# Two tile tables for the routed feed-forward part: 42 full tiles fixed from the first 24 sequences, the last sequences sorted between the first tiles

## Chip, core and metric

The kernel runs on one core of one Trainium2 chip. The metric is the device time of one execution in microseconds; the time before is the median of three runs. One further execution was profiled, and all rows come from it.

## The reference

It is one transformer block with adaptive normalisation over x of (32, 256, 128), float32:

```python
mod = (_silu(L0_c) @ L0_wmod).reshape(32, 6, 1, -1)
h = _layernorm(x) * (1 + ca) + sa
x = x + ga * attention(h)           # 16 heads of 64, rms norm, causal mask, softmax over the queries
h = _layernorm(x) * (1 + cb) + sb
x = x + gb * ffn(h)
# ffn, for every token: sigmoid scores of 32 experts in 4 groups of 8; the 2 best groups;
# the 6 best experts in them, weights normalised * 0.2; each silu(h @ w_gate) * (h @ w_up) @ w_down, 64 wide;
# plus a shared expert, plus 0.1 * one of 16 anchors, 32 wide, chosen by the best expert
```

## The kernel before

Five engines run in order, each with an instruction list of its own, and meet at semaphores.

**Attention** takes the 32 sequences one after the other (`sequence(b, par)`), each in four quads u = 0 to 3 of two head pairs; its code is written out, without a loop. TensorE does the scores (`scores`, L1387), the projections for later quads (`three`, L425 to L427), `project_out` and `attend` (L1402). DVE masks scores and takes minima (L1676), and splits z (`z_low`, L1662); ScalarE takes exponentials; POOL scales v (`scale_v`, vn, L1192).

**Routing** of a sequence s is spread over the quads of the next ones: `modulate2` (POOL) makes the feed-forward input; `input_transposes` and `logits` (TensorE), `input_out` and `logits_out` (ScalarE, an Exp) make the scores; then POOL and DVE in turn: `one_more`, `sigmoids`, `selection`, `sort_groups`, `group_scores`, `group_ranks`, `mask_groups`, `group_codes`, `largest`, `wants`, `pick`, `sums_of_picks`, `weigh`. The pair of groups a token takes is one of six buckets. `places_in` and `places_out` count how many tokens of its bucket come before a token; `scatter_ids` (POOL, two indirect DMAs, L630) writes its number to that place of its bucket in DRAM. SyncE stores the token's record (`rows_store`, `weights_store`).

After the last sequence, the routing of sequences 29, 30 and 31 is finished, each function at the end of each engine's list. Then `totals` counts the buckets, and `chunk_table` (DVE, L648 to L677, a chain of small instructions, each waiting for the one before) makes from the counts a table of 69 tiles of 128 tokens: each belongs to one bucket, and so to two groups of weights.

**Feed-forward** goes by tiles, `tile(c, slot, n)`. The first three are written out, the other 66 are a hardware loop of 11 rounds of six (`each_tile`). POOL gathers a tile's ids (L699), two tiles ahead the records (L704), and scatters the results (L710); in the loop a wait of POOL carries a small `spare` instruction (`alone`, L398). TensorE multiplies gate, up and anchors for two groups (L425 to L427), turns the hidden values of the tile before (L777) and the input of the next (L782), and does the down projection of the tile before (L789, 22 instructions). ScalarE takes Silu; DVE the products (L895, L899), `input_low` (L890) and the result (L926, L928).

The order on an engine is written by hand. The end of TensorE's list between attention and tiles is:

```python
transpose_att(pe, last_b, pQ[0])
...
input_transposes(pe, NB - 2, 0)
logits(pe, NB - 2)
places_in(pe, NB - 3, 1)
...
totals(pe)
ffn_tensor(pe)
```

Of the kernel before, what the change touches and what calls it, by code (L numbers as in the profile page):

```python
# [23 lines left out]
def adaln_block_kernel(nc, x, W_qkv, b_qkv, W_o, b_o, gate_w, gate_bias, w_gate, w_up, w_down,  # L24
# [23 lines left out]
    LIST = NTL + 3  # L48
    RECORD = 2 * D + RW + D
# [8 lines left out]
    with ExitStack() as ctx:  # L58
# [63 lines left out]
        rT = sb("rT", [P, S])  # L122
        sig = sb("sig", [P, KT, E])
# [30 lines left out]
        multiples = sb("multiples", [P, NTILE])  # L154
        tiles_of = sb("tiles_of", [P, BUCKETS])
        ends = sb("ends", [P, BUCKETS])
# [46 lines left out]
        steps_of = sb("steps_of", [P, BUCKETS, NTILE])  # L203
        past = sb("past", [P, LIST, BUCKETS])
        bucket = sb("bucket", [P, LIST])
        work = sb("work", [P, 2, LIST])

# [85 lines left out]
        total_ps = sem("total_ps")  # L293
        table_step = sem("table_step")
# [117 lines left out]
        pRT, pRL = banks[2], banks[0]  # L412
# [56 lines left out]
        def input_transposes(pe, s, par):  # L469
            pe.wait_ge(hrow_step, s * MODULATE_STEPS + MODULATE_STEPS)  # L470
            for k in range(KT):
                ins = pe.transpose(pRT[:, k * P:(k + 1) * P], hrow[:, par, k, :], ident[:])
            ins.then_inc(xT_ps, 1)

        def input_out(act, s):
            act.wait_ge(xT_ps, s + 1)
            act.activation(rT[:], pRT[:, 0:S], ACT.Copy).then_inc(rT_done, 1)

        def logits(pe, s):
            pe.wait_ge(rT_done, s + 1)  # L480
            for k in range(KT):
                ins = pe.matmul(pRL[:, k * E:(k + 1) * E], rT[:, k * P:(k + 1) * P], gwT[:], start=True, stop=True)
            ins.then_inc(logit_ps, 1)

        def logits_out(act, s):
            act.wait_ge(logit_ps, s + 1)
            act.activation(sig[:].rearrange("p k e -> p (k e)"), pRL[:, 0:KT * E], ACT.Exp, scale=-1.0).then_inc(exp_done, 1)

        def one_more(pool, s):
            pool.wait_ge(exp_done, s + 1)  # L490
            pool.tensor_tensor(den[:], sig[:], ones[:, 0:KT * E].rearrange("p (k e) -> p k e", k=KT), ALU.add).then_inc(den_done, 1)
# [107 lines left out]
        def places_in(pe, s, par):  # L599
            pe.wait_ge(code_step, s * CODE_STEPS + CODE_STEPS)  # L600
            pe.matmul(pRT[:, 0:KT * BUCKETS], sooner[:], onehot[:].rearrange("p k n -> p (k n)"), start=True, stop=False)
            pe.matmul(pRT[:, 0:KT * BUCKETS], ones_h[:], before[:, par].rearrange("p k n -> p (k n)"), start=False,
                      stop=True).then_inc(place_ps, 1)

        def places_out(act, s):
            act.wait_ge(place_ps, s + 1)
            act.activation(ahead[:].rearrange("p k n -> p (k n)"), pRT[:, 0:KT * BUCKETS], ACT.Copy).then_inc(ahead_done, 1)
# [1191 lines left out]
```

## Time and profile before

| what | value |
|---|---|
| median of 3 runs | 1476.49 us (1476.26 to 1477.34) |
| profiled execution, own time | 1480.29 us |
| its span, first to last instruction | 1478.6 us |
| mean granted clock of TensorE | 0.976 of full |
| busy: TensorE, DVE, ScalarE, POOL | 93%, 74%, 66%, 64% |

The span is about 1.7 us less than the execution's own time, which includes what lies around it. A busy share is a mean over the whole span, so the stages have to be read one by one. In rows of a timeline the bracket is the engine's idle time before the instruction and what ended it.

### The profile page before, as it was taken

How to read it: one execution, taken by the hardware profiler on the slowest of the kernel's cores; microseconds unless marked ns; L12 is line 12 of the kernel's file. 1: busy time of each engine (PE TensorE's matmuls, PEld its weight loads, DVE VectorE, ACT ScalarE, POOL GpSimd, SP SyncE). 2: the span in 40 equal slices, each digit the busy share in tenths (PEclk: the TensorE clock that was granted, in tenths of full speed). 3: DMA queues.
4: the chain of work that ended last, by engine and by line, in shares of the span. 5: the costliest groups of instructions: out<-in, count | busy, mean ns of one | idle time of the engine just before them, and what ended most of it. 6: DMA issues, size and time to landing. Idle time of an engine off the chain costs nothing.

```text
span 1478.6 us, 39006 instructions
## 1 busy us (share of the span) xinstructions
PE 1380.3 (93%) x11021; PEld 1182.6 (80%) x11022; DVE 1097.6 (74%) x4893; ACT 970.0 (66%) x3360; POOL 944.3 (64%) x2059
## 2 busy tenths in 40 slices
PE   6999999999999999999999982499999999999998
PEld 4787877777878787777787771499999999999998
DVE  4778888888888888888888874466666666666665
ACT  3998888889888888898888880133333333333333
POOL 2757677677776776777767757355555555555554
PEclk9999999999999999999999995699999999999999
DMA  7510110111101111111010101111111111111110
GB/s 184 141 28 21 38 28 24 42 23 38 28 23 43 22 24 42 23 38 28 23 43 23 31 24 26 26 40 30 37 32 37 37 39 39 27 37 39 37 37 9
DMA packets 76364, 55.86 MB, mean 38 GB/s; under 512 B 32735, under 2 KB 69954, under 8 KB 76224
## 3 DMA queue, kind: packets, MB, share of 16 engines
q1 hardware_dynamic: 65120, 35.75, 9.4%
q0 software_dynamic: 11104, 18.44, 4.7%
q8 instruction: 64, 1.05, 0.4%
q14 instruction: 76, 0.62, 0.4%
HBM read 37.00 MB, written 19.03 MB: 38 GB/s over the span
## 4 chain that ended last, share of the span: by engine, by line
PE 47%; POOL 31%; DVE 8%; issue 7%; ACT 5%; DMA 1%; POOLq 0%; another core or an unknown queue 0%; SPq 0%; DVEq 0%
PE bank L789 11%; PE bank L425 8%; PE bank L426 7%; PE bank L427 7%; POOL vn L1192 6%; PE bank L777 6%; DVE s_sb L1676 5%; POOL token_ids L630 4%; PE bank L1402 4%; ACT s_sb L1557 3%; PE bank L1387 3%; POOL rstd L449 1%; POOL hmod L1177 1%; POOL hmul L465 1%; POOL rstd L1169 1%
## 5 line engine op out<-in xcount | busy, mean ns | idle before, releaser
L1557 ACT ACTIVATE s_sb<-s_sb,smin 128x256 f32<-128x256 f32 (+1 forms) x1024 | 454.2, 454 | 96.6 <-DVE smin L1676 96.4
L1676 DVE CUSTOM_DVE_ANT_0 s_sb<-bank,causal 128x256 f32<-128x256 f32 (+1 forms) x1024 | 293.6, 353 | 16.9 <-PE bank L1387 15.4
L1192 POOL TENSOR_TENSOR vn<-v_sb,rz 128x256 f32<-128x256 f32 x256 | 159.1, 622 | 170.7 <-DVE rz L1667 169.9
L854 ACT ACTIVATE act_sb<-bank 128x512 f32<-128x512 f32 x138 | 82.6, 599 | 217.4 <-PE bank L427 217.4
L1387 PE MATMUL bank<-qk_sb 64*128 64x256 f32 (+1 forms) x2048 | 202.1, 337 | 2.2 <-DVE v_sb L1658 2.2
L1557 ACT ACTIVATION_READ_ACCUMULATOR s_sb<-s_sb,smin 128x1 f32 x1024 | 202.9, 198 | 0.0
L1402 PE MATMUL bank<-s_sb,vn 128*64 128x256 f32 (+1 forms) x2048 | 196.2, 334 | 0.8 <-POOL vn L1192 0.8
L1387 PEld LDWEIGHTS bank<-qk_sb 64*128 64x128 f32 x2048 | 166.2, 187 | 36.3 <-issue 21.9
L425 PE MATMUL bank<-wgu_hi,hT_hi 128*128 (+1 forms) x483 | 182.3, 377 | 2.6 <-DVE hT_lo L890 2.6
L789 PE MATMUL bank<-wd,hidT 128*128 (+1 forms) x1518 | 180.8, 275 | 0.0
L789 PEld LDWEIGHTS bank<-wd,hidT 128*128 128x128 f32 x1518 | 174.9, 192 | 0.0
L1402 PEld LDWEIGHTS bank<-s_sb,vn 128*64 128x64 f32 x2048 | 127.6, 137 | 56.3 <-issue 2.1
L398 POOL TENSOR_TENSOR spare<-ones 128x1 f32<-128x1 f32 x264 | 64.5, 244 | 169.3 <-DVE y_sb L928 160.9
L426 PE MATMUL bank<-wgu_lo,hT_hi 128*128 (+1 forms) x483 | 169.4, 351 | 0.0
L427 PE MATMUL bank<-wgu_hi,hT_lo 128*128 (+1 forms) x483 | 168.4, 349 | 0.0
L895 DVE TENSOR_TENSOR prod_sb<-bank,act_sb 128x512 f32<-128x512 f32 x138 | 95.5, 692 | 94.2 <-PE bank L427 94.2
L425 PE MATMUL bank<-nT_hi,wqk_hi 128*128 128x256 f32 x512 | 157.8, 308 | 1.1 <-DVE nT_lo L1650 1.1
L427 PE MATMUL bank<-nT_hi,wqk_lo 128*128 128x256 f32 x512 | 144.2, 282 | 0.0
L426 PE MATMUL bank<-nT_lo,wqk_hi 128*128 128x256 f32 x512 | 143.7, 281 | 0.0
L859 ACT ACTIVATE hidT<-bank 128x512 f32<-128x512 f32 (+1 forms) x138 | 75.1, 544 | 74.0 <-PE bank L777 65.2
L1547 ACT ACTIVATE qk_sb<-bank,nbq 128x256 f32<-128x256 f32 x256 | 118.1, 461 | 2.8 <-PE bank L427 2.8
L1548 ACT ACTIVATE qk_sb<-bank,bqkv 128x256 f32<-128x256 f32 x256 | 119.2, 466 | 0.0
(231 smaller groups left out, 3381.4 us busy)
## 6 DMA issues: line engine op xcount, KB each, us to landing
mod_bc<-mod_table SPq DMA_DIRECT2D x32, 192.0 KB, 3.1
mod_bc<-mod_rows SPq DMA_DIRECT2D x32, 128.0 KB, 3.2
token_rows<-hrow SPq DMA_DIRECT2D x32, 128.0 KB, 2.6
token_rows<-x_all SPq DMA_DIRECT2D x32, 128.0 KB, 2.5
token_rows<-mod_bc SPq DMA_DIRECT2D x32, 128.0 KB, 2.7
stage<-in_L_attn_W_qkv_dram SPq DMA_DIRECT2D x1, 1536.0 KB, 8.2
token_rows<-cw SPq DMA_DIRECT2D x32, 48.0 KB, 1.7
ids_sb<-token_ids,place_sb POOLq DMA_INDIRECT x72, 2.7
```

The lines of the kernel that those rows point to most:

```text
L425: pe.matmul(dst, lhs_hi, rhs_hi, start=start, stop=False)
L426: pe.matmul(dst, lhs_hi, rhs_lo, start=False, stop=False)
L427: return pe.matmul(dst, lhs_lo, rhs_hi, start=False, stop=stop)
L789: return pe.matmul(dst, hidT[:, n, :], w, start=start, stop=stop)
L895: dve.tensor_tensor(prod_sb[:, x], pU[x][:], act_sb[:, x], ALU.mult).then_inc(prod_done, 1)
L1192: pool.tensor_tensor(vn[:, j % 4].rearrange("p k (h d) -> p k h d", d=DH), v_sb[:, :, j * P:(j + 1) * P].rearrange("p k (h d) -> p k h d", ...
L1387: ins = pe.matmul(pS[j % 2 * 2 + h][:, cols], qk_sb[r, j % 2, 1, keys], qk_sb[r, j % 2, 0, k * P:S], start=True, stop=True)
L1402: ins = pe.matmul(pZ[h * DH:(h + 1) * DH, p * S + k * P:p * S + S], vn[:, j % 4, k, h * DH:(h + 1) * DH], src[:, 0:S] if k == 0 else src[: ...
L1547: act.activation(qk_sb[:, j % 2, 0], pQ[bank][:, 0:S], ACT.Identity, bias=nbq[:, j:j + 1])
L1548: act.activation(qk_sb[:, j % 2, 1], pQ[bank][:, S:2 * S], ACT.Identity, bias=bqkv[:, j, 1:2]).then_inc(qk_done, 1)
L1557: ins = act.activation(s_sb[:, n, cols], s_sb[:, n, cols], ACT.Exp, bias=smin[:, n, k:k + 1], scale=-1.0, accum_out=zsum[:, j % 4, k, h:h ...
L1676: ins = dve.tensor_tensor_reduce(s_sb[:, n, cols], pS[j % 2 * 2 + h][:, cols], causal[:, cols], 1.0, 3e38, ALU.add, ALU.min, smin[:, n, k: ...
```

## The change

Counting 24 sequences is enough to say which bucket the first 42 tiles belong to, if only full tiles are taken: 24 x 256 tokens, less at most 127 left over in each of six buckets, are over 42 x 128. So there are two tables. Table one (tiles 0 to 41) is made on DVE in six parts, `table_part(dve, 0, ...)`, at the ends of quads 1 and 3 of sequences 28, 29 and 30, from totals taken by TensorE and ScalarE in sequence 27. In sequence 31, POOL gathers the ids of three tiles (quad 1) and the records of two (quad 2): `first_gathers`. Table two (tiles 42 on) is made in tiles 16 to 21.

The routing of sequences 29 to 31 leaves the ends of the lists and comes into the first tiles, by a `routing(c)` in each engine's `tile`, at its end on DVE and POOL, ahead of the down projection on TensorE, and at the start of the next tile on ScalarE. In it:

- TensorE: input transposes of sequence 30 in tile 0, of 31 in tile 4; both logits in tile 5; places of 29, 30, 31 in tiles 3, 10, 14; totals in 14. In the next tile, `shared_up` waits until ScalarE has taken the result.
- ScalarE: the copies of these, one tile later, and one Exp for both logits (from tile 5).
- DVE: tile 0 `stats(31)`, `sort_groups(29)`; 1 `group_ranks(29)`; 2 `largest(29)`; 3 `pick`, `sums_of_picks(29)`; 6 `sigmoids(30)`; 7 to 9 sort, ranks, largest of 30; 10 pick and sums of 30 and `sigmoids(31)`; 11 to 14 the same of 31; 16 to 21 table two.
- POOL: tiles 0 to 5 sequence 29 (`scatter_ids` in 5), with `center(31)` in 1 and `modulate2(31)` in 3; 6 to 12 sequence 30; 10 to 16 sequence 31, `scatter_ids` in 12 and 16.

The results of TensorE's routing lie in an unused half of bank 7. `rT` and `sig` become double. All 69 tiles are written out, so `alone` adds no instruction.

The core of the diff:

```diff
+    COUNTED = 24
+    FULL = (COUNTED * S - BUCKETS * (P - 1)) // P
...
+            first, n = ((0, FULL), (FULL, LIST - FULL))[phase]
...
+            if part == 0:
+                dve.wait_ge(totals_out_done, phase + 1)
+                then(dve.tensor_tensor(counts[:], totals_sb[:], place0[:], ALU.subtract))
+                then(dve.tensor_tensor(steps_of, rowwise(multiples[:]).broadcast_to([P, BUCKETS, NTILE]),
+                                       row(counts[:]).broadcast_to([P, BUCKETS, NTILE]), ALU.is_lt if phase else ALU.is_le))
+                then(dve.tensor_reduce(tiles_of[:], steps_of, AX_X, ALU.add))
+                if phase:
+                    then(dve.tensor_tensor(tiles_of[:], tiles_of[:], used[:, 0:BUCKETS], ALU.subtract))
+                else:
+                    then(dve.tensor_scalar(tiles_of[:], tiles_of[:], -1.0, None, ALU.add))
+            elif part == 1:
+                then(dve.tensor_copy(now[:, PAD:], tiles_of[:]))
+                for step in (1, 2, 4):
+                    then(dve.tensor_tensor(other[:, PAD:], now[:, PAD:], now[:, PAD - step:PAD - step + BUCKETS], ALU.add))
+                    now, other = other, now
+            elif part == 2:
+                now = ends[:, 1]
+                then(dve.tensor_tensor(grid, row(tile_no).broadcast_to(whole), rowwise(now[:, PAD:]).broadcast_to(whole), ALU.is_ge))
+                then(dve.tensor_reduce(in_bucket, grid, AX_X, ALU.add))
+                if phase:
+                    then(dve.tensor_tensor(delta[:], used[:, 1:BUCKETS + 1], used[:, 0:BUCKETS], ALU.subtract))
+                    then(dve.tensor_tensor(delta[:], delta[:], tiles_of[:], ALU.subtract))
+                else:
+                    then(dve.tensor_scalar(delta[:], tiles_of[:], -1.0, None, ALU.mult))
+                    then(dve.tensor_scalar(capped[:], now[:, PAD - 1:], float(FULL), None, ALU.min))
...
+            elif part == 4:
+                then(dve.tensor_scalar(w0, w0, float(P), None, ALU.mult))
+                then(dve.tensor_scalar(w1, in_bucket, float(REGION), None, ALU.mult))
...
+            else:
+                then(dve.tensor_scalar(w1, in_bucket, 2.5, None, ALU.is_ge))
+                then(dve.tensor_tensor(w0, w0, w1, ALU.add))
...
+                dve.tensor_copy(table[:, 0, cols], w0).then_inc(table_made, 1)
...
         def each_tile(eng, body):
-            for c in range(3):
-                body(c, c, 0)
-            with eng.Fori(0, (NTL - 3) // RING) as i:
-                for k in range(RING):
-                    body(i * RING + (3 + k), (3 + k) % RING, i if k < 3 else i + 1)
+            for c in range(NTL):
+                body(c, c % RING, c // RING)
...
+        def ids_gather(pool, c, slot):
+            pool.tensor_copy(place_sb[:, slot:slot + 1], rows_of[:, c:c + 1]).then_inc(place_sb_made, 1)
+            pool.wait_ge(place_sb_made, c + 1)
+            pool.indirect_dma_start(ids_sb[:, slot:slot + 1], None, ids_dram,
+                                    bass.IndirectOffsetOnAxis(ap=place_sb[:, slot:slot + 1], axis=0)).then_inc(ids_in[slot], 16)
+
+        def gather(pool, c, slot, n):
+            rows = (COUNTED if c < FULL else NB) * S
+            pool.wait_ge(ids_in[slot], n * 16 + 16)
+            pool.indirect_dma_start(rec[:, slot, :], None, rows_dram[0:rows, :],
+                                    bass.IndirectOffsetOnAxis(ap=ids_sb[:, slot:slot + 1], axis=0),
+                                    bounds_check=rows - 1, oob_is_err=False).then_inc(rec_in[slot], 16)
+
+        def first_gathers(pool, step):
+            if step == 0:
+                for par in range(2):
+                    pool.wait_ge(ids_out[par], COUNTED * 16)
+                pool.wait_ge(table_made, 1)
+                for c in range(3):
+                    ids_gather(pool, c, c)
+            else:
+                pool.wait_ge(rows_out, COUNTED * 48)
+                for par in range(2):
+                    pool.wait_ge(weights_out[par], COUNTED * 8)
+                pool.wait_ge(rec_cleared, 1)
+                for c in range(2):
+                    gather(pool, c, c, 0)
...
             def tile(c, slot, n):
                 if not below(c, 2):
                     scatter(c - 2, (slot - 2) % RING)
                 if not below(c, 3):
-                    alone(pool, out_done[(slot + 3) % RING], n * 16 + 16 if slot >= 3 else n * 16, 2)
-                ids_gather(c + 3, (slot + 3) % RING)
-                gather((slot + 2) % RING, n if slot < 4 else n + 1)
+                    pool.wait_ge(out_done[(slot + 3) % RING], n * 16 + 16 if slot >= 3 else n * 16)
+                if c + 3 == FULL:
+                    pool.wait_ge(table_made, 2)
+                    for par in range(2):
+                        pool.wait_ge(ids_out[par], NB * 16)
+                ids_gather(pool, c + 3, (slot + 3) % RING)
+                if c + 2 == FULL:
+                    pool.wait_ge(rows_out, NB * 48)
+                    for par in range(2):
+                        pool.wait_ge(weights_out[par], NB * 8)
+                gather(pool, c + 2, (slot + 2) % RING, n if slot < 4 else n + 1)
+                routing(c)
...
                 input_turn(c + 1, (slot + 1) % RING, n if slot < 5 else n + 1)
+                if c + 1 == FULL:
+                    pe.wait_ge(table_made, 2)
                 load_groups(c + 1, slot + 1)
+                pe.wait_ge(prod_done, c * 4 + 2)
+                routing(c)
                 if not below(c, 1):
                     ga, gb = groups(slot - 1)
-                    pe.wait_ge(prod_done, c * 4 + 2)
                     down(c - 1, ga, gb)
...
+                if c in (4, 5, 6, 11, 15):
+                    act.wait_ge(y_step, c - 1)
...
+            act.wait_ge(attT_ps, NB)
...
+                    if is_last(b) and u in (1, 2):
+                        first_gathers(pool, u - 1)
...
             pe.wait_ge(s_masked, NB * PAIRS * 2)
-            input_transposes(pe, NB - 2, 0)
-            logits(pe, NB - 2)
-            places_in(pe, NB - 3, 1)
...
+                    if u % 2 and COUNTED + 4 <= b < COUNTED + 4 + TABLE_PARTS // 2:
+                        table_part(dve, 0, (b - COUNTED - 4) * 2 + u // 2)
...
             z_low(NB * QUADS - 2)
-            sort_groups(dve, NB - 3)
             z_low(NB * QUADS - 1)
-            group_ranks(dve, NB - 3)
             residual(last_b, pQ[0])
-            stats(dve, NB - 1)
-            largest(dve, NB - 3)
```

## Rows read from the trace of the kernel before

**Rows 1.** Windows: start:end, length, then busy us (and instructions) of each engine, clock, DMA
```profile
808.49:835.27 26.78, 25.91 (x226) 21.20 (x225) 22.52 (x126) 23.43 (x90) 19.90 (x47) 1.00 0.10 25
910.00:920.00 10.00, 0.00 (x0) 0.00 (x0) 3.87 (x28) 0.00 (x0) 6.28 (x22) 0.50 0.03 5
980.00:1470.00 490.00, 490.00 (x3548) 454.83 (x3547) 332.67 (x775) 189.66 (x451) 265.15 (x513) 1.00 0.13 35
```

**Rows 2.** Chain of waits: start, us, what; end of attention, first tile, tiles
```profile
868.94 0.22 PE bank L472 x2
...
874.78 0.58 PE bank L482 x4
...
891.66 0.60 DVE zT_lo L1662
...
894.25 0.66 PE bank L1421 x2
...
940.25 0.49 PE bank L782
...
941.58 0.79 PE bank L425
...
1002.91 2.46 PE bank L789 x22
...
1079.02 2.46 PE bank L789 x22
```

**Rows 3.** Timeline of ScalarE, last z of sequence 31
```profile
890.28 0.60 ACT L1569 ACTIVATE zT_hi<-bank 128x512 fp32r<-128x512 f32 x1 [4.31 <-PE bank L1402]
```

**Rows 4.** Timeline of DVE, two of the 30 instructions of the table
```profile
925.04 0.61 DVE L656 TENSOR_TENSOR past<-iota_c,ends 128x432 f32<-128x432 f32 x1
...
930.07 0.20 DVE L671 TENSOR_SCALAR work<-bucket 128x72 f32<-128x72 f32 x1
```

**Rows 5.** Timeline of DVE, first masks of quads: 29 u=2, u=3; 30 u=0, u=3; 31 u=0
```profile
819.59 0.42 DVE L1676 CUSTOM_DVE_ANT_0 s_sb<-bank,causal 128x256 f32<-128x256 f32 x1 [0.23 <-PE bank L1387]
...
826.25 0.43 DVE L1676 CUSTOM_DVE_ANT_0 s_sb<-bank,causal 128x256 f32<-128x256 f32 x1 [0.28 <-PE bank L1387]
...
833.64 0.39 DVE L1676 CUSTOM_DVE_ANT_0 s_sb<-bank,causal 128x256 f32<-128x256 f32 x1
...
853.03 0.42 DVE L1676 CUSTOM_DVE_ANT_0 s_sb<-bank,causal 128x256 f32<-128x256 f32 x1 [0.28 <-PE bank L1387]
...
859.71 0.43 DVE L1676 CUSTOM_DVE_ANT_0 s_sb<-bank,causal 128x256 f32<-128x256 f32 x1
```

**Rows 6.** Timeline of TensorE, `project_out` in quad 0 of sequence 30
```profile
836.58 0.38 PE L425 MATMUL bank<-zT_hi,woT_hi 128*128 128x256 f32 x1 [0.75 <-DVE zT_lo L1662]
```

**Rows 7.** Timelines of POOL and TensorE: sequence 31, and the first gathers
```profile
870.75 0.29 POOL L596 TENSOR_TENSOR cw<-wpick,wscale 128x64 f32<-128x64 f32 x1
872.34 0.61 POOL L1192 TENSOR_TENSOR vn<-v_sb,rz 128x256 f32<-128x256 f32 x1 [1.29 <-DVE rz L1667]
...
874.84 0.20 POOL L552 TENSOR_TENSOR before<-before,onehot 128x6 f16<-128x6 f16 x1
...
875.20 0.17 PE L601 MATMUL bank<-onehot,sooner 128*128 128x12 f16 x1
...
931.93 0.19 POOL L697 COPY place_sb<-rows_of 128x1 uint32<-128x1 uint32 x1 [4.84 <-DVE table L677]
...
935.64 0.96 POOL L699 DMA_INDIRECT ids_sb<-token_ids,place_sb  x1 [0.27 <-DMA ids_sb<-token_ids,place_sb]
```

**Rows 8.** Timeline of ScalarE, the only change of function set near the tiles
```profile
941.06 1.28 ACT L854 ACT_TABLE_LOAD   x1
```

**Rows 9.** Timeline of DVE and TensorE where one tile ends and the next begins
```profile
1003.92 0.28 DVE L890 TENSOR_TENSOR hT_lo<-bank,hT_hi 128x128 fp32r<-128x128 f32 x1
...
1005.10 0.19 PEld L425 LDWEIGHTS bank<-wgu_hi,hT_hi 128*128 128x128 f32 x1
...
1005.48 0.29 DVE L926 TENSOR_TENSOR y_sb<-bank,rec 128x128 f32<-128x128 f32 x1 [0.67 <-PE bank L789]
```

More of the change, by code:

```diff
@@ L631, in scatter_ids, with totals @@
                                         ids_u[:, par, k:k + 1], None).then_inc(ids_out[par], 16)
[L633 to L637 removed]
+        TOTALS = slice(KT * BUCKETS, KT * BUCKETS + BUCKETS)
+        def totals(pe, s, dst):
+            pe.matmul(dst[:, TOTALS], ones_h[:], before[:, s % 2, 0], start=True, stop=True).then_inc(total_ps, 1)
@@ L652, in chunk_table @@
-            then(dve.tensor_copy(ends[:, 0:1], tiles_of[:, 0:1]))
-            for n in range(1, BUCKETS):
-                then(dve.tensor_tensor(ends[:, n:n + 1], ends[:, n - 1:n], tiles_of[:, n:n + 1], ALU.add))
-            whole = [P, LIST, BUCKETS]
-            then(dve.tensor_tensor(past[:], row(iota_c[:]).broadcast_to(whole),
-                                   ends[:].rearrange("p (a n) -> p a n", a=1).broadcast_to(whole), ALU.is_ge))
-            then(dve.tensor_reduce(bucket[:], past[:], AX_X, ALU.add))
@@ L672, in chunk_table, with rowwise @@
[L672 to L686 removed]
+            def rowwise(v):
+                return v.rearrange("p (a n) -> p a n", a=1)
@@ L928, in result, with routing @@
                 dve.tensor_tensor(y_sb[:, slot, :], y_sb[:, slot, :], rec[:, slot, D:2 * D], ALU.add).then_inc(y_done, 1)
+            def routing(c):
+                if c == 0:
+                    stats(dve, NB - 1)
+                    sort_groups(dve, NB - 3)
+                elif c == 1:
+                    group_ranks(dve, NB - 3)
+                elif c == 2:
+                    largest(dve, NB - 3)
+                elif c == 3:
+                    pick(dve, NB - 3)
+                    sums_of_picks(dve, NB - 3)
+                elif c == 6:
+                    sigmoids(dve, NB - 2)
+                elif c == 7:
+                    sort_groups(dve, NB - 2)
+                elif c == 8:
+                    group_ranks(dve, NB - 2)
+                elif c == 9:
+                    largest(dve, NB - 2)
+                elif c == 10:
+                    pick(dve, NB - 2)
+                    sums_of_picks(dve, NB - 2)
+                    sigmoids(dve, NB - 1)
+                elif c == 11:
+                    sort_groups(dve, NB - 1)
+                elif c == 12:
+                    group_ranks(dve, NB - 1)
+                elif c == 13:
+                    largest(dve, NB - 1)
+                elif c == 14:
+                    pick(dve, NB - 1)
+                    sums_of_picks(dve, NB - 1)
+                elif 16 <= c < 16 + TABLE_PARTS:
+                    table_part(dve, 1, c - 16)
             def tile(c, slot, n):
                 ring = slot % 2
+                if c in (0, FULL):
+                    dve.wait_ge(table_made, 2 if c else 1)
                 ga, gb = groups_of(dve, c)
```

300 lines of the change are left out of this document (168 added, 132 removed).

## The prediction

> **What bounds the kernel now.** I read three views in this order: the busy table by windows, the chain of waits, and the timeline of each engine round the places that the diff touches. The windows show three stages. In attention TensorE is busy 25.91 us of a sequence of 26.78. In the feed-forward part it is busy all of the 490 us shown, and between the two there is a hole: from 910 to 920 us TensorE runs no matmul, at a granted clock of 0.50 [rows 1]. The chain of waits gives the ends of the hole. The last attention work is the transposes of L1421, 894.25 + 0.66 = 894.91 us; the first feed-forward transpose (L782) is at 940.25 and the first gate matmul at 941.58 [rows 2]. In the hole stand the routing of the last three sequences, the 30 DVE instructions of the table, and the first gathers. After it tiles come at one pace: the down projections start 76.11 us apart over ten tiles, 7.61 us each, TensorE after TensorE [rows 2].
>
> **The hole closes.** After the change the first five gathers no longer depend on the last sequences, so the first L782 can follow L1421 directly. From L782 to the first gate matmul is 1.33 us, and those steps (ScalarE's high part, DVE's low part) stay. One more thing goes: DVE holds the last `z_low` behind `sort_groups(NB-3)`, which waits for POOL. ScalarE finished its input at 890.28 + 0.60 = 890.88, yet it starts at 891.66 [rows 2, 3]; with about 0.15 us for the handover, 0.63 us are won. So the first gate matmul could be at 894.91 - 0.63 + 1.33 = 895.6 instead of 941.58: 46.0 us. Everything below is taken from that.
>
> **Table one, inside attention: 8.5 us.** Six parts go on DVE at the ends of quads 1 and 3 of sequences 28 to 30. The 432-wide instruction takes 0.61 us, a 72-wide one 0.20, with its wait about 0.24 [rows 4]. Interpolated (0.41 us over 360 elements), the 384-wide pair of part 0 takes 0.60 each and the 252-wide ones 0.43 with their wait. That gives 1.68 for part 0 (two wide, two small), 0.96 for part 1 (four small), 1.34 each for parts 2 and 3 (two of 252, two small), 1.44 for part 4 (six small) and 2.40 for part 5 (ten): 9.2 us. Is there cover? The mask of quad 2 starts after DVE was idle for just 0.23 us, that of quad 3 after 0.28, and that of the next sequence's quad 0 after no idle time [rows 5]. In quad 3 DVE sets the pace: in an ordinary sequence it lasts 833.64 - 826.25 = 7.39 us, in sequence 30, which has no `norm(b + 2)`, 859.71 - 853.03 = 6.68 [rows 5]: five instructions less, 0.71 us less. TensorE then waits 0.75 us for that `zT_lo` in each sequence [rows 6], and with 25.91 of 26.78 busy it can't catch up. So parts 1, 3 and 5 count in full (4.7), and parts 0, 2 and 4 in full but for 0.23 each (4.46 - 0.69 = 3.8): 8.5 us. The bounds are 0, if all were hidden, and 9.2.
>
> **First gathers, in sequence 31: 3.3 us.** `first_gathers(0)` comes on POOL behind `weigh` (ends 870.75 + 0.29 = 871.04). Three ids gathers with their copies took 931.93 to 935.64 + 0.96 = 936.60, 4.67 us. POOL's next idle time is 1.29 us, so it is 3.4 us late at the codes of sequence 28, which end at 874.84 + 0.20 = 875.04; TensorE takes them up at 875.20 in `places_in` [rows 7], in order, with the output projection, `attend` and the scores of quad 3 queued behind. Hence 3.3 us on TensorE, and through the scores on the masks, the exponentials and POOL's last `vn`. The two record gathers of step 1 stand in the slack which that delay makes: POOL's second `vn` of quad 3 waits for DVE, which waits for the late scores. If POOL were covered it would be 0; if step 1 counted too (two at no more than the 1.56 us of an ids gather), 6.4.
>
> **What moves into the tiles: 2.3 us.** On TensorE each instruction counts, as it has no idle time there. Two sequences' input transposes at 0.22, two logits at 0.58 [rows 2], three places and one total at about 0.1 to 0.15 each (the 0.17 of L601 [rows 7] overlaps its neighbours): 2.0 us. On ScalarE, one joint Exp among Silus: each change of function set is a table load of 1.28 us [rows 8]. One load can run in ScalarE's idle time at the end of a tile, and the Exp must wait for `y_step`; the second makes silu(0) of tile 6 later by at most its 1.28 us, where DVE's product has idle time before it and TensorE needs it only for the down projection. I take 0.3 us, bounds 0 and 2.6.
>
> The row agrees with the Trainium skill (ScalarE: Activation LUTs, What ACT_TABLE_LOAD costs) on the load itself; that section adds a drain of about as much again, 2.66 us per switch. By it, an estimate, two switches would be 5.3 us and the sum would be smaller by up to 2.7; no row here shows such a drain, since the load at 941.06 has nothing behind it that was ready.
>
> DVE gets the sorting of three sequences, one `stats` and table two, about 19 us over tiles 0 to 21, in lumps of at most 2.4 us (part 5, or pick, sums and sigmoids). It is busy 332.67 of 490 us, 5.17 of each 7.61 [rows 1], and idles 0.67 us in front of L926; its `hT_lo` is ready at 1003.92 + 0.28 = 1004.20, 0.90 us before TensorE takes it at 1005.10 [rows 9]. A lump of 2.4 us thus overruns these two by 0.8, and the idle times before its two products take that. I count 0; each of some five big lumps could cost 0.8, so 4 is the upper bound. POOL idles there too and loses the `spare` instructions of the loop form; its scatters and gathers run two tiles ahead. ScalarE's new waits for `y_step` end about when its first Silu can start anyway, and TensorE's new waits are for work issued a tile earlier. SyncE's stores wait off the path. The wait for table two stands at tile 39 on POOL, some 17 tiles after it is made.
>
> **The loop written out: 0.** Ten successive tile periods of 7.61 span at least one loop boundary, and none is seen in the pace [rows 2]. The Trainium skill (Runtime: NRT & Kernel Launch, Instruction fetch mechanics) says that a taken branch can break the sequential fetch of instructions, which is a reason for writing loops out. By that rule something would be gained at each of ten boundaries; the rows show nothing to gain.
>
> **Clock: 1.0 us.** TensorE's new pause of 3.3 us in sequence 31 may bring the half clock earlier than before. What follows it in the tail is less than a quad's work (25.91 / 4 = 6.5 us), since the next sequence's projections and values are missing; I estimate 4, so the cost is between 0 and 4; I take 1.0, as in the old tail the half clock covers part of it anyway. The first tiles start at the half clock before and would do so after; if they don't, up to 3 us come back.
>
> **Sum.** 46.0 - 8.5 - 3.3 - 2.3 - 1.0 = 30.9 us. The profiled execution had 1480.29 us, 1.7 more than its span of 1478.6, and 3.8 more than the median of 1476.49. So 1449.4 for it, and 1476.49 - 30.9 = 1445.6 for the median.
>
> **Rivals.**
> (a) As summed: 1445.6, own range 1440 to 1452. 0.60.
> (b) The new DVE and POOL work in attention is hidden: 46.0 - 2.3 = 43.7 gained, 1432.8. For it speaks that DVE is busy for only 22.52 us of a sequence's 26.78 [rows 1]; against it, the quad without `norm` and the wait of 0.75 us. 0.14.
> (c) The moved work lengthens the tiles: with DVE's 19 us on the path, 12 us gained, 1464.6. For it speaks that TensorE is in order and that `turn`, `shared_up` and the down projection each wait for DVE; against it, the 2.44 us that DVE has free in each tile. 0.13.
> (d) Slower: the 69 tiles written out are supplied more slowly than the loop of six. It decides from 30.9 / 69 = 0.45 us per tile on; at 0.7 the time is 1445.6 + 48.3 = 1493.9. Against it: attention is written out already and TensorE got 226 matmuls in 26.78 us, 8.4 per us, where the tiles need 3548 in 490, 7.2 per us [rows 1]. 0.04.
> (e) The change doesn't do what it says: table one or a gather comes so late that TensorE still waits. Each us late is one off; the first records are gathered about two quads before they are needed. Between 1452 and 1476: 0.09, most of it under 1460.
>
> **Range and chances.** (a), the upper half of (b) and the lower parts of (c) and (e) are in 1434 to 1458; about 0.1 lies under and 0.1 over. Within 0.2% (3 us, what a measurement of this kernel can tell) only a mixture of (c) and (e) would fall, 0.02; slower is (d), 0.04; faster 0.94.
>
> **What the profile would show.** The first L782 within 1 us of the last L1421 (the hole closed); attention's end some 11 us later than 894.9 (else (b)); sequences 28 to 30 longer by about 2.5, 2.5 and 3.6 us; a wait of about 3 us for `before` ahead of L601 in sequence 31; tiles at 7.61 us, with only tiles 0 to 14 longer by TensorE's own additions (else (c)), and the same pace from tile 22 on (else (d)); two table loads round tile 6. I am wrong if DVE had more cover in attention than the row of 0.23 us says, or if the tiles' pace changes, as 0.1 us in it makes 7 us.

## The result: 0.993 of the time before, a third of the gain forecast

| kernel | median | range | ratio to before, 95% interval |
|---|---|---|---|
| before | 1476.91 us (4 runs) | 1476.26 to 1478.78 | |
| changed | 1466.63 us (4 runs) | 1464.87 to 1468.99 | 0.993, 0.9917 to 0.9943 |

The change gained 10.3 us. The forecast was 30.9, and 1466.63 lies above its range.

The page of the changed kernel begins as follows (busy us, share of the span, instructions). TensorE's busy time is 7 us more than before (1380.3 us; most of it is the granted clock, as shown below), and its share has risen from 93% to 95%:

```profile
span 1464.8 us, 37274 instructions
...
PE 1387.4 (95%) x11022; PEld 1186.8 (81%) x11022; DVE 1098.2 (75%) x4926; ACT 973.1 (66%) x3363; POOL 910.2 (62%) x1797
```

The start of a profiled execution varies by 2 to 3 us, so I measure from a mark inside attention: the transposes L1598 (L1421 before) of one sequence, at 714.48 us before and 711.78 after. Where attention ends, the chain of waits of the changed kernel (start, us, what) now reads:

```profile
903.57 0.66 PE bank L1598 x2
904.23 0.73 issue
904.95 0.46 PE bank L920
906.31 0.79 PE bank L432
```

The first feed-forward transpose, L920, follows attention directly; before, it came 45.3 us behind [rows 2]. From the mark to the first gate matmul are 194.5 us, and before 227.1: 32.6 us gained, against 33.2 forecast for all terms up to there. From that matmul to the end of the span are 558.5 us, and before 537.0: 21.5 us lost, against 2.3 forecast. 32.6 - 21.5 = 11.1, which is the measured 10.3 within 0.8.

Of the 21.5, the last 46 tiles give none: they come 7.573 us apart, against 7.612 before, which is 1.7 us less. The wait for table two at tile 39 doesn't show. From the last L920 to the end of the span are 14.8 us instead of 11.7, which is 3.1 us more. All of it lies behind the last scatter: in both kernels its issue starts 8.4 us behind the start of that transpose, and then the span ends 6.4 us behind it instead of 3.2. In the trace POOL's closing drain lasts 6.02 us there instead of 2.88. What lengthens it is open; the written-out loop alone does not, as the kernel before with its loop written out has 2.87. The rest is in tiles 0 to 22: the 23 steps from one input transpose (L920, before L782) to the next sum to 196.7 us, before 176.6, so 20.2 us more. Step k ends with the transpose of tile k's input, which TensorE does in tile k - 1. DVE's `routing(c)`, at the end of tile c, delays the next tile, so it falls into step c + 2. In us:

| kernel | 5 | 7 | 8 | 12 | 13 | 14 | 16 | 18 | 19 | 20 | 21 | 22 | 23 |
|---|---|---|---|---|---|---|---|---|---|---|---|---|---|
| changed | 11.44 | 8.64 | 8.37 | 10.07 | 8.53 | 15.27 | 8.54 | 8.28 | 8.37 | 8.50 | 7.92 | 8.20 | 8.89 |

All other steps are between 7.1 and 7.8. The windows (start:end, length, busy us and instructions of each engine, clock, DMA) show it too. [rows 1] had TensorE busy all the time here:

```profile
980.00:1050.00 70.00, 61.49 (x427) 56.22 (x426) 44.20 (x138) 22.20 (x55) 37.19 (x68) 0.95 0.13 35
1000.00:1050.00 50.00, 42.46 (x288) 38.78 (x289) 30.13 (x91) 16.30 (x41) 26.91 (x49) 0.93 0.12 32
1100.00:1150.00 50.00, 50.00 (x366) 46.58 (x366) 34.48 (x82) 19.35 (x46) 25.21 (x28) 1.00 0.15 41
```

DVE is no busier in the bad windows than in the good one: 30.13 of 50 us against 34.48. A full engine would look different.

The clock column shows a second loss. In steps 5 and 14 TensorE's granted clock fell. In step 14 it stood for 5.09 us, and when it went on the clock was at the lower of its two levels, 1.2 of 2.4 GHz, as the third row shows:

```profile
934.84:946.28 11.44, 9.53 (x59) 8.46 (x58) 7.32 (x25) 2.91 (x9) 6.87 (x11) 0.85 0.12 33
1012.46:1027.73 15.27, 10.18 (x57) 9.09 (x56) 6.30 (x18) 3.18 (x8) 9.64 (x18) 0.78 0.09 24
1022.50:1027.00 4.50, 4.41 (x15) 3.83 (x16) 2.44 (x6) 0.82 (x2) 2.75 (x4) 0.50 0.04 15
```

The price can be read from the same two steps at the full clock. In the version with fills below, whose first tiles are the same, step 5 has the same pause (1.89 us, here 1.91) and takes 9.83 us. In the version with the other order on POOL, TensorE is busy for 7.85 us of step 14. The two rows:

```profile
936.40:946.23 9.83, 7.94 (x60) 7.20 (x59) 7.10 (x25) 2.92 (x9) 5.57 (x10) 1.00 0.13 38
```

```profile
1010.94:1019.61 8.67, 7.85 (x58) 7.08 (x56) 5.84 (x18) 3.06 (x8) 6.89 (x14) 1.00 0.12 35
```

So the lower clock cost 1.6 us in step 5 and 2.3 in step 14, some 4 us. The larger part is standing: over the 23 steps TensorE is idle for 16.6 us, and before for 2.6.

The table of waits from 895 to 1102 us, tiles 0 to 23, names who stood for whom (sum, times, longest; PEld are TensorE's weight loads, which wait beside its matmuls, so the two don't add up):

```profile
DVE y_sb L1088 <- issue: 16.6, 15, 1.4
...
PEld bank L432 <- DVE y_sb L1088: 14.4, 9, 5.3
ACT ahead L618 <- DVE y_sb L1088: 11.6, 2, 5.9
...
PE bank L432 <- DVE y_sb L1088: 7.6, 5, 5.1
```

L1088 is the first half of `result(c - 2)`. TensorE's `shared_up` waits for it (`y_step`), and so does ScalarE in the tiles where it takes a routing result. The worst place is tile 13; its timeline (start, us, engine, line, operation, and in the bracket the idle time before and what ended it):

```profile
1014.07 0.68 DVE L1061 TENSOR_TENSOR hid<-prod_sb,rec 128x512 f32<-128x512 f32 x1
...
1016.90 0.60 PE L915 MATMUL bank<-ident,hid 128*128 128x128 f32 x4
...
1019.98 0.21 POOL L523 TENSOR_TENSOR gscore<-sorted 128x8 f32<-128x8 f32 x1
1020.23 0.19 DVE L532 TENSOR_TENSOR ge<-gscore 128x32 f32<-128x32 f32 x1 [5.48 <-POOL gscore L523]
...
1020.90 0.19 DVE L539 TENSOR_REDUCE rank<-gt 128x8 f32<-128x32 f32 x1
1022.25 0.29 DVE L1088 TENSOR_TENSOR y_sb<-bank,rec 128x128 f32<-128x128 f32 x1 [1.16 <-issue]
...
1022.59 0.47 PE L432 MATMUL bank<-wgu_hi,hT_hi 128*128 128x128 f32 x1 [5.09 <-DVE y_sb L1088]
```

Two things stand ahead of the result. `group_ranks(31)`, at the end of tile 12 on DVE, waits 5.48 us for POOL, which has to do its gathers and `scatter_ids(30)` first. And between DVE's last routing instruction and the result 1.16 us pass in "issue": there the next tile's two group numbers are read from the table into registers (`groups_of`, L737). In a tile without routing work the same idle time is shorter and ends with TensorE's down projection, so nothing is late. This row of the changed kernel answers to L926 in [rows 9]:

```profile
1104.45 0.29 DVE L1088 TENSOR_TENSOR y_sb<-bank,rec 128x128 f32<-128x128 f32 x1 [0.57 <-PE bank L927]
```

### The profile page after: what moved, and what is told of

Read it like the earlier page. It is cut to its first block, busy times and chain, and to the rows that moved or that the text cites. A ratio compares the mean times of both kernels' runs of the same rounds, so it can differ in the third digit from the quotient of the medians.

```text
span 1464.8 us, 37274 instructions
## 1 busy us (share of the span) xinstructions
PE 1387.4 (95%) x11022; PEld 1186.8 (81%) x11022; DVE 1098.2 (75%) x4926; ACT 973.1 (66%) x3363; POOL 910.2 (62%) x1797
## 4 chain that ended last, share of the span: by engine, by line
PE 44%; POOL 30%; DVE 14%; issue 8%; ACT 1%; DMA 1%; DVEq 1%; SPq 0%; POOLq 0%; ACTq 0%
PE bank L927 9%; PE bank L432 7%; PE bank L434 7%; PE bank L433 6%; DVE s_sb L1842 6%; POOL vn L1392 6%; PE bank L1579 5%; PE bank L915 5%; POOL token_ids L641 4%; PE bank L1564 3%; DVE zT_lo L1828 1%; POOL hmod L1377 1%; POOL rstd L456 1%; POOL rrms L1381 1%; POOL hmul L472 1%
## 5 line engine op out<-in xcount | busy, mean ns | idle before, releaser
L774 POOL DMA_INDIRECT out_dram<-y_sb,ids_sb x69 | 75.9, 1100 | 228.2 <-DVE y_sb L1090 217.1
L432 PE MATMUL bank<-wgu_hi,hT_hi 128*128 (+1 forms) x483 | 182.3, 378 | 14.8 <-DVE y_sb L1088 7.6
L915 PE MATMUL bank<-ident,hid 128*128 128x128 f32 x759 | 118.9, 276 | 0.3 <-ACT hidT L1002 0.3
```

The costliest lines, as they stand in the source:

```text
L432: pe.matmul(dst, lhs_hi, rhs_hi, start=start, stop=False)
L915: ins = pe.transpose(t[:, n * P:(n + 1) * P], hid[:, ring, (first + n) * P:(first + n + 1) * P], ident[:])
```

## Experiments

My theory: DVE's routing costs by its place. It stands in order ahead of the register reads and of the result, and TensorE waits for the result. The rival is that DVE is full in those tiles, and where its work stands changes nothing. Gains below are differences of medians to the changed kernel's 1466.63; ratios and their 95% intervals are to the kernel before, measured again beside each version (medians 1476.0 to 1477.1).

**One order on POOL.** In tile 12, `group_scores(31)` ahead of `scatter_ids(30)`:

```diff
                 elif c == 12:
-                    scatter_ids(pool, NB - 2, 0)
                     group_scores(pool, NB - 1)
+                    scatter_ids(pool, NB - 2, 0)
```

> The changed kernel with one order turned round: in tile 12, POOL does group_scores(31) ahead of scatter_ids(30). Theory A (the lost time is DVE being late with y_step, because its in-order routing waits for POOL): the wait of 5.5 us for gscore goes, tile 13's period falls from 15.3 us to 8 to 9, and the time falls by 6 to 7.5 us, to about 1460. Theory B (TensorE's own added work and ScalarE's waits and table loads lengthen the tiles): tile 13 has none of these, so at most 1 us. Theory C (POOL and its transfers are behind): the work on POOL is the same, the stall moves to tile 14, no change in the sum.

1461.64 us (0.9902, 0.9886 to 0.9919), 5.0 less, which is under the 6 to 7.5 expected. Step 14 fell from 15.27 to 8.66, of which 2.3 are the clock, which stays at 1.00; steps 15 and 16 are up by 2.2 together. DVE's wait is down to 1.17 us, and the standing in "issue" is still there:

```profile
1014.34 0.19 DVE L532 TENSOR_TENSOR ge<-gscore 128x32 f32<-128x32 f32 x1 [1.17 <-POOL gscore L523]
...
1016.40 0.29 DVE L1088 TENSOR_TENSOR y_sb<-bank,rec 128x128 f32<-128x128 f32 x1 [1.16 <-issue]
```

**The register reads ahead of the routing.** At the end of each tile DVE reads the next tile's groups, and then does the routing:

```diff
-                ga, gb = groups_of(dve, c)
+                ga, gb = next_groups.pop()
...
                 weighted(c, slot, ring, 1, gb)
+                if c + 1 < NTL:
+                    next_groups.append(groups_of(dve, c + 1))
                 routing(c)
```

> The changed kernel, but DVE reads the two group registers of the next tile ahead of the routing of this tile, not behind it. Theory A: in a tile with routing the two loads (0.30 us each and what follows them, 1.0 to 1.4 us between DVE's last instruction and the result) stand behind the routing and so on the path; read ahead they run beside it. Of the 20 tiles with DVE routing some 12 are longer than 7.57 us by 0.3 us or more; each gains up to 1.1 us, together 8 to 12 us, time about 1456. Theory B: nothing changes, as TensorE and ScalarE do the same: 1466. If the loads wait for DVE to be empty wherever they stand, little is gained (under 3 us).

1456.78 us (0.9868, 0.9851 to 0.9885), 9.85 less. In its profile step 5 is 8.30 instead of 11.44 (1.6 of this is the lower clock of the changed kernel), step 12 is 8.22 instead of 10.07, and step 14 still 13.45, as the wait for POOL is left. The result now follows the last piece of routing at once (table two, tile 18):

```profile
1062.14 0.17 DVE L699 TENSOR_TENSOR delta<-delta,tiles_of 128x6 f32<-128x6 f32 x1
1062.43 0.29 DVE L1088 TENSOR_TENSOR y_sb<-bank,rec 128x128 f32<-128x128 f32 x1
```

**How much DVE work a tile hides.** Fills of 128x384 (0.38 us each, every one waited for) at the end of tiles 26 to 65, 1, 2, 3, 4 and 6 of them in eight tiles each; once in the changed kernel, once with the register reads ahead:

```diff
+                elif 26 <= c < 66:
+                    for _ in range((1, 2, 3, 4, 6)[(c - 26) // 8]):
+                        table_steps[0] += 1
+                        dve.memset(table_sb[:], 0.0).then_inc(table_step, 1)
+                        dve.wait_ge(table_step, table_steps[0])
```

> The changed kernel with 1, 2, 3, 4 or 6 idle fills of 128x384 on DVE, each waiting for the one before, at the end of tiles 26 to 33, 34 to 41, 42 to 49, 50 to 57, 58 to 65 (nothing uses the result). It is the price of a pure DVE lump by its size, with nothing on the other engines. Theory A: no cost up to about 1.1 us (the loads take 1.2 and shared_up can wait until 2.3 us after DVE's last instruction), then nearly one for one: with 0.4 us for a fill the periods would be 7.57, 7.57, 7.7, 8.1, 8.9 us, and the time about 1482. Theory B and the reading of the prediction (2.4 us free in each tile): 7.57 in all groups, 1466.

> The calibration of before (1, 2, 3, 4 and 6 fills of 128x384 on VectorE ahead of the result in eight tiles each), now with the register loads of the next tile ahead of the fills. There one fill cost 0 a tile, two 0.2, three 0.7, four 1.25, six 2.3 us. Theory one (the loads and the 1.0 to 1.4 us of standing they cost sit in one chain with the fills): the threshold moves up by what the loads no longer stand there for, about 0.8 to 1.2 us, so that three fills cost under 0.2 us a tile, four 0.1 to 0.6 and six 1.1 to 1.6. Rival (the threshold is the busy share of VectorE in a tile, which the order doesn't change): the same costs as before within 0.2 us a tile.

One run each, 1507.51 and 1466.00 us. What the middle one of the eight tiles took beyond 7.57 us:

| fills | 1 | 2 | 3 | 4 | 6 |
|---|---|---|---|---|---|
| in the changed kernel | 0 | 0.2 | 0.7 | 1.25 | 2.3 |
| with the reads ahead | 0 | 0 | 0 | 0.3 | 1.3 |

From a threshold on, each fill costs its 0.52 us in full (0.38 and the wait), so no later idle time takes any of it up. The threshold is about 0.7 us of work, less than the 1.1 I expected, and with the reads ahead it is 1.0 us higher. The timelines of DVE show a tile with three fills, first in the changed kernel, then with the reads ahead:

```profile
1257.54 1.43 DVE L1129 MEMSET table_sb<- 128x384 f32 x3
1260.33 0.29 DVE L1088 TENSOR_TENSOR y_sb<-bank,rec 128x128 f32<-128x128 f32 x1 [1.36 <-issue]
```

```profile
1264.58 1.43 DVE L1129 MEMSET table_sb<- 128x384 f32 x3 [0.40 <-issue]
1266.05 0.29 DVE L1088 TENSOR_TENSOR y_sb<-bank,rec 128x128 f32<-128x128 f32 x1
```

**DVE's routing behind the result.** The same instructions in a different place, between the result and the next tile's first product:

```diff
                     result(c - 2, (slot - 2) % RING)
+                routing(c - 1)
                 product(c, 0)
...
                 weighted(c, slot, ring, 1, gb)
-                routing(c)
```

> As the changed kernel, but VectorE's routing work of tile c stands in tile c + 1, behind the result L1088 instead of ahead of it. Theory one (what costs is that the result of a tile stands behind the work and behind the register loads, and TensorE's shared_up waits for the result): the result no longer waits for the work, the intervals with work of the tables or the order in them fall to 7.6 to 8.0 us, and those of 11.44 and 10.07 us to under 8.5; the wait for POOL's group scores (5.5 us) moves with the work and goes as well, since POOL has them 0.9 us after the result; 12 to 16 us of the 22.4 are given back, 1451 to 1455. Rival (VectorE is simply full in those tiles, and where the work stands in them changes nothing): the product L1057 of the next tile is late by the work instead, TensorE then waits for its banks, and the sum of the intervals stays within 3 us: 1463 to 1468.

1451.07 us (0.9824, 0.9808 to 0.9840), 15.6 less. The 23 steps sum to 179.2 us instead of 196.7, 2.7 more than before. The rival falls: the work is the same, DVE is busy for 1098.8 us in all (1098.2 in the changed kernel), TensorE's idle time in them is 5.3 us instead of 16.6, and from step 2 on its granted clock stays at 1.00. `group_ranks(31)` still waits 2.65 us for POOL, which I had expected to go as well. The result is already out, so `shared_up` is not held up. The next product is: TensorE later stands 0.94 us for DVE's `hid`, and step 15 takes 8.76 us, 1.2 too long. DVE first, then TensorE:

```profile
1010.41 0.29 DVE L1088 TENSOR_TENSOR y_sb<-bank,rec 128x128 f32<-128x128 f32 x1 [0.59 <-PE bank L927]
1010.73 0.29 DVE L1090 TENSOR_TENSOR y_sb<-y_sb,rec 128x128 f32<-128x128 f32 x1
1013.68 0.19 DVE L532 TENSOR_TENSOR ge<-gscore 128x32 f32<-128x32 f32 x1 [2.65 <-POOL gscore L523]
...
1014.51 0.68 DVE L1057 TENSOR_TENSOR prod_sb<-bank,act_sb 128x512 f32<-128x512 f32 x1
```

```profile
1016.42 2.72 PE L927 MATMUL bank<-wd,hidT 128*128 x22 [0.94 <-DVE hid L1067]
```

The window of it, against 61.49 us of TensorE in the changed kernel:

```profile
980.00:1050.00 70.00, 69.06 (x503) 64.07 (x502) 53.30 (x161) 27.00 (x66) 47.07 (x84) 1.00 0.15 37
```

**The attention terms.** The first gathers later, and table one's parts in other quads:

```diff
-                    if is_last(b) and u in (1, 2):
-                        first_gathers(pool, u - 1)
+                    if is_last(b) and u == 2:
+                        first_gathers(pool, 0)
...
             scale_v(NB * PAIRS - 1, PAIRS - 1, NB * 4)
+            first_gathers(pool, 1)
```

> As the changed kernel, but the two first gathers on GpSimd are issued at the end of quad 2 of the last sequence and behind its last scaling of V, instead of in quads 1 and 2. Theory (the 4.3 us by which the last sequence is longer is the wait of TensorE's places and of the scaled V behind GpSimd's gathers, 875.98 to 880.45): the last sequence is 3 to 4.3 us shorter, the first tile starts no later for it, and the time is 1462.3 to 1463.6. Rival one (the gathers then come too late for the first tile): the gain in the sequence goes to a wait ahead of the first input turn, and the time is 1466 to 1468. Rival two (the 4.3 us are the clock, .64 to .79 in that stretch, and nothing of GpSimd): 1465.5 to 1467.5.

1462.93 us (0.9909, 0.9892 to 0.9925), 3.7 less. The last interval of attention, from one L1598 to the next, was 24.16 us in the changed kernel and is 19.53 (before: 19.85), so 4.6 us shorter. L920 then starts 3.1 us behind L1598 instead of 1.4, as it waits for the first gather, so 1.7 of it goes back.

```diff
                         value_rows(b, par, 2, pS[0])
+                        if 28 <= b:
+                            table_part(dve, 0, (0, 2, 4, 5)[b - 28])
...
-                    if u % 2 and COUNTED + 4 <= b < COUNTED + 4 + TABLE_PARTS // 2:
-                        table_part(dve, 0, (b - COUNTED - 4) * 2 + u // 2)
+                    if u == 2 and b in (28, 29):
+                        table_part(dve, 0, (b - 28) * 2 + 1)
```

> As the changed kernel, but table one's parts stand in quad 0 of the last four sequences ahead of the sorting, and in quad 2 of sequences 28 and 29, instead of in quads 1 and 3. Theory (the 8.5 us that sequences 28 to 31 are longer by are VectorE's parts ahead of the scores that TensorE waits for in quads 1 and 3, and quads 0 and 2 have room): 5 to 8 us less in those four sequences, 1458.5 to 1461.5. Rival (VectorE has no room in any quad, so each part costs its length wherever it stands): within 1.5 us of the changed kernel, 1465 to 1468.

1462.91 us (0.9910, 0.9894 to 0.9927), 3.7 less. That is between theory and rival. The first four of the last five intervals sum to 109.2 us, in the changed kernel to 114.1 and before to 106.3; of the 4.9 gained, 1.6 are a stretch of lower clock that the changed kernel had and this version has not. The last interval is 0.8 longer, at a mean clock of 0.76 instead of 0.81 and with no more idle time of TensorE. So quads 0 and 2 hide 3.3 us of the parts, about half of what they cost in quads 1 and 3.

**Together.** Routing behind the result, the order on POOL, the gathers and the parts:

> Four edits in the changed kernel together: VectorE's routing of tile c behind the result in tile c + 1, GpSimd's group scores of the last sequence ahead of the scattering in tile 12, the first gathers at the end of quad 2 and behind the last scaling of V, and table one's parts in quads 0 and 2. Alone the first gave 15.6 us against the changed kernel, the gathers 3.7, the parts 3.7 and the order in tile 12 5.0 (of which the first already has all but some 1 us). Theory (they shorten different stretches: the tiles, the last sequence, sequences 28 to 31): 1443 to 1446, the feed-forward 541 to 543 us from the first input turn to the end of the span. Rival (the gathers and the parts both shorten the same stretch, the last sequence, and the first tile then waits for its gather): the feed-forward as said, but only 3 to 4 us of attention, 1447 to 1449.

1442.40 us (0.9771, 0.9757 to 0.9784), 24.2 less than the changed kernel and 33.9 less than before: the fastest version here. The five intervals at the end of attention sum to 128.9 us (138.3 in the changed kernel, 126.2 before). L920 waits 3.5 us for its gather, and this wait is the next thing to shorten:

```profile
898.22 0.48 PE L920 MATMUL bank<-ident,rec 128*128 128x128 f32 x1 [3.52 <-DMA rec<-token_rows,ids_sb]
```

With the register reads at the end of the tile as well:

> As the four edits together, and the register loads of the next tile also stand ahead, at the end of the tile (9.85 us when done alone, 1.1 us of threshold a tile in the calibration). Theory (the result is late by what stands ahead of it in VectorE's order; with the work behind the result nothing stands ahead of it but the loads, which an ordinary tile covers with 0.57 us to spare, so the loads' place is worth nothing more): within 1 us of the version without it. Rival (the loads' place is worth its 1.1 us in each tile whose product is late, since the work behind the result makes the next result late too): 2 to 4 us less.

1444.98 us (0.9788, 0.9775 to 0.9801), 2.6 us more, where I expected less than 1 either way; the two intervals overlap. The profiled executions don't show it behind a mark in attention, the same transposes (here L1599 and L1605): from those at 658.17 and 659.60 to the end of their spans, 1440.4 and 1441.6, they take 782.2 and 782.0 us. So once the routing is behind the result, the place of the reads is worth nothing in the tiles (the 23 steps sum to 178.9 us in both); where the 2.6 us come from is open.

**The steady tile.** Why 7.573 instead of 7.612 us, 2.7 us over 69 tiles? The kernel before with its loop written out, with TensorE's wait for the anchors' product (`prod_done`) ahead of taking the group registers, and with both:

```diff
-            for c in range(3):
-                body(c, c, 0)
-            with eng.Fori(0, (NTL - 3) // RING) as i:
...
+            for c in range(NTL):
+                body(c, c % RING, c // RING)
...
-                    ga, gb = groups(slot - 1)
                     pe.wait_ge(prod_done, c * 4 + 2)
+                    ga, gb = groups(slot - 1)
```

> The kernel before with its 69 tiles written out, and nothing else changed (waits with constant counts so carry no spare instruction on POOL). In the changed kernel a tile of the even stretch takes 7.573 us, before 7.612. If writing out is the reason, this run has 7.57 and is 2.4 to 2.7 us faster than before, about 1474. If the shorter tile comes from something else (the moved wait for prod_done, bank use), 7.61 and 1476.9. If supply of written-out code were a cost, slower than 1478.

> The kernel before, with one statement moved: TensorE waits for the anchors' product ahead of taking the two group registers into the instructions of the down product, instead of behind it. The changed kernel has it so, and its steady tile is 7.573 us against 7.612. Theory (the 0.04 us a tile is this wait's place): the interval of the tiles is 7.57 us, 69 x 0.04 = 2.7 us less, 1473 to 1475. Rival (it is the loop's being written out; that was run on the kernel before alone and left the tile at 7.61, so only in company of something else): 7.61 us and 1476 to 1478.

> The kernel before with both: the loop over tiles written out, and TensorE's wait for the anchors' product ahead of taking the group registers. Each alone left the tile at 7.61 us; the changed kernel has both, and its steady tile is 7.57. Theory (it takes both: with constants in place of the loop's registers and the wait ahead, the down product's first matmul is issued sooner): 7.57 us, 1473 to 1475. Rival (it is something else in the changed kernel): 7.61 us, 1475.5 to 1477.5.

1476.80 us (0.9994, 0.9985 to 1.0004), 1475.60 (0.9996, 0.9987 to 1.0005) and 1475.61 (0.9999, 0.9989 to 1.0009). All three keep the tile at 7.61 us. The loop's form is worth nothing, and the 0.04 us of the changed kernel come from something else, which stays open. By the timelines two thirds of it lie in the matmuls of the second group (gate, up and anchors): 1.826 us from first to last instead of 1.853.

## Why the prediction was wrong

| step | predicted | in the trace |
|---|---|---|
| last transposes of attention to first gate matmul | 45.3 less | 44.6 less |
| the last five intervals of attention | 12.2 more | 12.1 more |
| moved into tiles 0 to 22 | 2.3 more | 20.2 more |
| other tiles | 0 | 1.7 less |
| end of the span | 0 | 3.1 more |

**The hole closes: right.** It leaves 0.73 us of "issue" ahead of L920, which I had not counted.

**Table one, the first gathers and the clock in attention: right in sum, in part by luck.** The five intervals between the L1598 are 0.28, 3.07, 1.88, 2.53 and 4.31 us longer than before. The first four, 7.8 us, answer to table one's 8.5, but 1.6 us of the second's 3.07 are clock and not table: with the same attention this interval took 29.85 us here, at a mean granted clock of 0.94, and 28.26 in the version with the other order on POOL, at 1.00 (changed kernel first):

```profile
792.40:822.30 29.90, 27.66 (x225) 22.32 (x226) 24.20 (x134) 23.60 (x90) 19.91 (x47) 0.94 0.10 27
```

```profile
792.40:820.70 28.30, 26.07 (x225) 21.30 (x226) 24.18 (x134) 23.47 (x91) 19.90 (x47) 1.00 0.11 29
```

So table one cost some 6.2 us, not 8.5, with 1.5, 1.9 and 2.5 where I had 2.5, 2.5 and 3.6. The last interval answers to 3.3 + 1.0 - 0.63 = 3.7 and took 4.3, but by other sizes: 2.0 us are more idle time of TensorE and 2.4 are more busy time for the same 99 matmuls, at a mean clock of 0.81 instead of 0.88. So I had the pause too long and the clock too cheap. The places stood for POOL as the prediction said, 2.83 us, and the clock was low behind that:

```profile
883.20 0.18 PE L612 MATMUL bank<-onehot,sooner 128*128 128x12 f16 x1 [2.83 <-POOL before L563]
```

```profile
882.00:886.00 4.00, 2.80 (x20) 2.12 (x22) 0.29 (x3) 1.93 (x9) 3.18 (x8) 0.79 0.09 21
886.00:890.00 4.00, 2.85 (x24) 1.98 (x20) 1.73 (x13) 1.65 (x6) 1.57 (x5) 0.78 0.36 102
890.00:894.00 4.00, 2.76 (x14) 2.16 (x16) 3.32 (x22) 2.56 (x12) 2.49 (x5) 0.64 0.02 4
```

**What moves into the tiles: wrong, and this is the step that failed.** "DVE gets the sorting of three sequences ... I count 0; each of some five big lumps could cost 0.8, so 4 is the upper bound." It cost 17.5 us in the trace (196.7 - 179.2, the same work behind the result) and 15.6 by the medians. Four things were missing from it:

1. I set a lump against DVE's idle time in front of L926 (0.67 us) and ahead of the next use of `hT_lo` (0.90 us) [rows 9]. But the register reads run in that idle time, and they can't start before the routing is issued. The calibration gives a threshold of 0.7 us, not 1.6.
2. I let "the idle times before its two products" take the overrun. Between the result and those products stands TensorE's `shared_up`, which waits for the result; it stops first, and at the full clock each us over the threshold is a us of TensorE.
3. I counted DVE's durations and none of its waits. A DVE function that needs POOL's result of the tile before waits in DVE's order: 5.48 us in tile 13, for a POOL that had other work first. The order on POOL alone was worth 5.0 us.
4. I priced the clock at the end of attention alone. Behind a long pause it falls in the tiles too, and that made steps 5 and 14 longer by some 4 us. It doesn't fall behind each pause: the 1.89 us of the version with fills left it at 1.00.

The remaining 2.7 us of the version with the routing behind the result stand where I had 2.3, and that they agree is luck. TensorE's own additions cost about 1.5 us (I had 2.0): the two logits are most of step 7's 1.07. ScalarE's two table loads in tile 6 cost 1.0, where I took 0.3 (bounds 0 and 2.6): 0.2 in step 7, where `shared_up` waits for the Exp, and 0.8 in step 8. Not in my sum were the late product of step 15, 1.2, and a gather that lands late and makes steps 19 and 20 longer by 0.9 each. Against these stand the first two steps, 14.6 us instead of 16.6 with less of the half clock in them, and the shorter steady tile, 0.8.

**Rival (c)** came true in its sign and its time, 1464.6, with 0.13. Its words, DVE's 19 us "on the path", were not the mechanism: the work itself fits in the tiles once it stands behind the result. **Rival (b)** falls with the attention row. **Rival (d)** falls: the pace of the tiles written out is 7.573 us, and in the kernel before 7.61 with and without the loop. The Trainium skill (Runtime: NRT & Kernel Launch, Instruction fetch mechanics) says that kernels prefer full unrolling because taken branches break the prefetch; in this kernel the ratio is 0.9994, so neither that gain nor a loss is seen. **Rival (e)** did not occur at the start of the tiles in the changed kernel, but it did in the versions with later gathers, at 1.7 to 2.8 us. In small it did occur there later: TensorE stood 0.63 us for the gather of tile 19.

## What to carry to other kernels

Before moving work into the idle time of an in-order engine, write down what stands behind it in that engine's list and who waits for that, register reads and waits for other engines included; the room is the time until the first waiter's need, not the engine's free share. Put such work directly behind the instruction that another engine waits for, not in front of it. And where moved work is handed back and forth between two engines, check the order on both, as one long piece on the other side stops the first in place. Price a long pause of TensorE at more than its length where the clock may fall behind it.

## What the runs showed of the hardware

- TensorE's granted clock fell to half behind the 5.09 us pause in tile 13, and its matmuls then took 2.3 us more. Behind a pause of 1.9 us in tile 4 it fell in one execution and not in another, a difference of 1.6 us.
- Two register reads of DVE from the table, behind its own last instruction, mostly show as 1.0 to 1.4 us of "issue" ahead of its next one. Moved ahead of the work, they are worth 1.0 us of it per tile.
- Waits and register reads hold up everything behind them on DVE. By the Trainium skill (PSUM — Partial Sum Buffer, Engine vs sequencer instructions) the queues of these engines are strictly first in, first out, and the 5.48 us above agree.
- ScalarE switches function set without any pause beside the loads. The version with the four edits, tile 6:

```profile
947.52 1.28 ACT L498 ACT_TABLE_LOAD   x1 [3.05 <-DVE y_sb L1088]
948.81 0.28 ACT L498 ACTIVATE sig<-bank 128x128 f32<-128x128 f32 x1
949.11 1.28 ACT L997 ACT_TABLE_LOAD   x1
950.40 0.60 ACT L997 ACTIVATE act_sb<-bank 128x512 f32<-128x512 f32 x1
```

From the start of the first load to the start of the Silu are 2.88 us, of which 2.56 are the two loads and 0.28 the Exp. The Trainium skill (ScalarE: Activation LUTs, What ACT_TABLE_LOAD costs) has 2.66 us for each switch with its drain, an estimate of 5.3 for two. The measurement decides: 1.28 a switch here.
